# The norm of the next stage's first four token tiles moved into the stage before it, with new step orders

**Profiler page.** How to read it: one execution, slowest core, us unless ns; L and a number is a source line. 1 busy time by engine, 2 the same in 40 slices (tenths; PEclk the granted TensorE clock), 3 DMA queues, 4 the chain that set the end, 5 groups by cost and what they waited for, 6 DMA issues and landing times. The chain is left out here.

```text
span 2402.7 us, 32330 instructions
## 1 busy us (share of the span) xinstructions
PE 2284.1 (95%) x10960; PEld 1837.5 (76%) x10960; DVE 1172.4 (49%) x2052; ACT 993.2 (41%) x2592; POOL 858.6 (36%) x696
## 2 busy tenths in 40 slices
PE   7999999999999988998999997989999999998999
PEld 5888888888888876777877764667788777886887
DVE  6323223222223238985244453666676666765322
ACT  5534333434434336664365554643443334433000
POOL 3323131313223217772133321334444444442441
PEclk9999999999999999999999998999999999998999
DMA  4121010202011003211010003011101111101111
GB/s 152 37 57 45 31 57 17 70 4 74 17 57 44 13 24 100 80 44 40 14 27 27 27 1 119 1 60 44 39 28 39 35 35 32 34 18 35 53 48 39
DMA packets 54189, 103.17 MB, mean 43 GB/s; under 512 B 7392, under 2 KB 8928, under 8 KB 53984
## 3 DMA queue, kind: packets, MB, share of 16 engines
q1 hardware_dynamic: 48640, 86.67, 12.1%
q0 software_dynamic: 3024, 11.01, 1.5%
q10 hardware_dynamic: 2448, 4.52, 0.5%
HBM read 100.09 MB, written 2.10 MB: 43 GB/s over the span
## 5 line engine op out<-in xcount | busy, mean ns | idle before, releaser
L64 PE MATMUL ps<-l_wo_hi,l_heads_hi 128*128 128x512 f32 x608 | 248.6, 409 | 11.7 <-DVE l_heads_lo L2194 6.9
L64 PE MATMUL ps<-all_xn_hi,l_wq_hi 128*128 128x512 f32 x608 | 249.3, 410 | 0.0
L68 PE MATMUL ps<-all_xn_lo,l_wq_hi 128*128 128x512 f32 x608 | 240.3, 395 | 0.0
L67 PE MATMUL ps<-all_xn_hi,l_wq_lo 128*128 128x512 f32 x608 | 239.8, 394 | 0.0
L68 PE MATMUL ps<-l_wo_lo,l_heads_hi 128*128 128x512 f32 x608 | 238.6, 393 | 0.0
L737 POOL TENSOR_TENSOR l_probs<-l_probs,l_recip 128x512 f32<-128x512 f32 x64 | 66.7, 1042 | 481.2 <-DVE l_recip L1019 481.0
L67 PE MATMUL ps<-l_wo_hi,l_heads_lo 128*128 128x512 f32 x608 | 238.3, 392 | 0.0
L1009 DVE TENSOR_TENSOR l_probs<-ps,l_bias 128x512 f32<-128x512 f32 x64 | 44.3, 692 | 216.9 <-PE ps L809 216.8
L64 PEld LDWEIGHTS ps<-l_wo_hi,l_heads_hi 128*128 128x128 f32 x608 | 114.8, 189 | 38.4 <-DVE l_heads_lo L2194 8.8
L1512 POOL TENSOR_TENSOR l_q<-l_straight,l_crossed 128x512 f32<-128x512 f32 x64 | 82.7, 1293 | 151.5 <-DVE l_crossed L1736 150.9
L68 PEld LDWEIGHTS ps<-all_xn_lo,l_wq_hi 128*128 128x128 f32 x608 | 114.0, 188 | 27.8
(11 more groups left out here) (306 smaller groups left out, 5665.3 us busy)
## 6 DMA issues: line engine op xcount, KB each, us to landing
l_stage<-in_l_wq SPq DMA_DIRECT2D x76, 256.0 KB, 2.6
l_stage<-in_l_wo SPq DMA_DIRECT2D x76, 256.0 KB, 2.6
l_stage<-in_l_wv SPq DMA_DIRECT2D x43, 256.0 KB, 2.6
l_stage<-in_l_wk SPq DMA_DIRECT2D x43, 256.0 KB, 2.7
moe_stage<-in_experts SPq DMA_DIRECT2D x32, 256.0 KB, 2.6
glu_w<-in_glu_w POOLq DMA_DIRECT2D x14, 512.0 KB, 3.8
glu_scales<-in_glu_scale SPq DMA_DIRECT2D x7, 512.0 KB, 3.6
glu_stage<-in_glu_w POOLq DMA_DIRECT2D x7, 512.0 KB, 3.9
```

The source lines that it names most:

```text
L64: ins = nc.tensor.matmul(out, wh, xh, start=first, stop=False)
L67: nc.tensor.matmul(out, wl, xh, start=False, stop=False)
L68: return nc.tensor.matmul(out, wh, xl, start=False, stop=last)
```

**Starting point.**

| what | value |
|---|---|
| time, median of 3 (lowest to highest) | 2404.56 us (2404.3 to 2406.45) |
| the profiled execution: time / span | 2404.51 us / 2402.7 us |
| TensorE busy, matmuls | 2284.1 us (95%) |
| VectorE / ScalarE / GpSimd busy | 1172.4 / 993.2 / 858.6 us (49 / 41 / 36%) |
| HBM read over the span | 100.09 MB, 43 GB/s |
| granted TensorE clock, mean of the span | 0.986 |
| chain that ended last, traced back in part: TensorE | 8% of the span |

**Computes.**

```python
def reference(x, ctx_4096, ...):          # x: 8 x 128 x 512, float32
    x = x + _L0_xattn_ref(_layernorm(x), ctx_4096, mask, bias, ln_weight, w_q, w_k, w_v, w_out)
    x = x + _L0_ffn_ref(_layernorm(x), gate_q, gate_s, up_q, up_s, down_q, down_s)
    x = x + _L1_xattn_ref(_layernorm(x), ctx_4096, Wq, Wk, Wv, Wo)
    x = x + _L1_ffn_ref(_layernorm(x), W, bias, A, Bf, coeffs, scales)
    x = x + _L2_xattn_ref(_layernorm(x), ctx_4096, ctx_4096)
    x = x + _L2_ffn_ref(_layernorm(x), U, S, V)
    x = x + _L3_xattn_ref(_layernorm(x), ctx_4096, ctx_4096, mask, wq, wk, wv, wo)
    x = x + _L3_ffn_ref(_layernorm(x), gate_w, expert_w)
    return x

def _L0_ffn_ref(x, ...):                   # the gated product; Wg, Wu, Wd are int4 with group scales
    gate_score = jax.nn.silu(jnp.einsum('bsh,ih->bsi', x, Wg))
    intermediate = gate_score * jnp.einsum('bsh,ih->bsi', x, Wu)
    return jnp.einsum('bsi,hi->bsh', intermediate, Wd)
```

**Modification.**

- A new class `Scales` does the moments, roots and normed tiles for half of the token tiles. Steps J0 to J4 at the end of the first, gated, narrow, middle and last attention stages do this for tiles 0 to 3 of the next stage; the tile ring `G.h` and the moments are now shared by all stages. Each stage norms only tiles 4 to 7 itself, and TensorE may transpose tiles 0 to 3 at once.
- The gated product's first group has its own list, with the transposes between its banks (through the two output banks); its other groups have a new order.
- In the first stage, SyncE issues the loads of context, x, identity and norm weight between its loads of weights; before, ScalarE issued them.
- In the narrow attention, `wk` and `wq` come in pieces by tile of 128 rows, and a product waits for its own piece.
- The middle, narrow and last stages have new step orders at their start (and LAST_FIRST_GROUP throughout).

The diff, cut to its core (the reordered lists of the middle stage and of the last stage's first group are left out; J0 to J4 stand in the middle one too):

```diff
+class Scales:
+
+
+
+    def __init__(self, t, G, half):
+        self.nc, self.G, self.tiles = t.nc, G, range(half * HB, (half + 1) * HB)
+        self.cols = slice(half * HB, (half + 1) * HB)
+        self.stats_made = t.sem(f"stats_made{half}")
+        self.small, self.moments = t.sem(f"ln_small{half}"), t.sem(f"ln_moments{half}")
+        self.rooted, self.scaled = t.sem(f"ln_rooted{half}"), t.sem(f"ln_scaled{half}")
+        self.h_made = t.sem(f"ln_h_made{half}")
+
+    def vector_moments(self, v):
+        nc, G = self.nc, self.G
+        for tile in self.tiles:
+            last = nc.vector.bn_aggr(G.mean_var[:, tile, :], G.stats[:, tile, :])
+        last.then_inc(self.small, 1)
+        v.wait_ge(self.small, 1)
+        nc.vector.tensor_scalar(G.var_eps[:, self.cols], G.mean_var[:, self.cols, 1], EPS, None, ALU.add
+                                ).then_inc(self.moments, 1)
+
+    def scalar_root(self, a):
+        G = self.G
+        a.wait_ge(self.moments, 1)
+        self.nc.scalar.activation(G.root[:, self.cols], G.var_eps[:, self.cols], ACT.Sqrt).then_inc(self.rooted, 1)
+
+    def vector_scales(self, v):
+        nc, G = self.nc, self.G
+        v.wait_ge(self.rooted, 1)
+        nc.vector.reciprocal(G.rstd[:, self.cols], G.root[:, self.cols]).then_inc(self.small, 1)
+        v.wait_ge(self.small, 2)
+        nc.vector.scalar_tensor_tensor(out=G.shift[:, self.cols], in0=G.mean_var[:, self.cols, 0], scalar=-1.0,
+                                       in1=G.rstd[:, self.cols], op0=ALU.mult, op1=ALU.mult).then_inc(self.scaled, 1)
+
+    def scalar_normed(self, a, tile):
+
+        G = self.G
+        a.wait_ge(self.scaled, 1)
+        self.nc.scalar.activation(G.h[:, tile % HB, :], G.x[:, tile, :], ACT.Identity, bias=G.shift[:, tile:tile + 1],
+                                  scale=G.rstd[:, tile:tile + 1]).then_inc(self.h_made, 1)
+
+    def vector_ahead(self, v, n):
+
+        if n == 0:
+            v.wait_ge(self.stats_made, HB)
+            self.vector_moments(v)
+        elif n == 1:
+            self.vector_scales(v)
+
+    def scalar_ahead(self, a, n):
+        if n == 0:
+            self.scalar_root(a)
+        else:
+            self.scalar_normed(a, n - 1)
+
+
...
+    def __init__(self, t, G):
+        self.nc, self.G = t.nc, G
+        self.rest = Scales(t, G, 1)
+        self.odd_made = t.sem("ln_odd_made")
+        self.turned, self.hi_done, self.lo_done = t.sem("ln_turned"), t.sem("ln_hi_done"), t.sem("ln_lo_done")
...
+    def vector(self, v):
+        nc, G = self.nc, self.G
+        self.rest.vector_moments(v)
         for tile in range(B):
             cols = slice(tile * P, (tile + 1) * P)
+            if tile == 1:
+                self.rest.vector_scales(v)
+            if tile in (2, 4):
+                odd = tile + 3
+                v.wait_ge(self.turned, odd - HB + 1)
+                nc.vector.tensor_scalar(G.h[:, odd % HB, :], G.x[:, odd, :], G.mean_var[:, odd, 0:1],
+                                        G.rstd[:, odd:odd + 1], ALU.subtract, ALU.mult).then_inc(self.odd_made, 1)
             v.wait_ge(self.hi_done, tile + 1)
...
+    def scalar(self, a):
         nc, G = self.nc, self.G
         for tile in range(B):
+            if tile == 1:
+                self.rest.scalar_root(a)
+            if tile in (2, 3):
+                even = 2 * tile
+                a.wait_ge(self.turned, even - HB + 1)
+                self.rest.scalar_normed(a, even)
             a.wait_ge(self.turned, tile + 1)
             cols = slice(tile * P, (tile + 1) * P)
             nc.scalar.copy(G.xn[0][:, :, cols], G.ps[:, tile, :].rearrange("p (c t) -> p c t", c=C)
                            ).then_inc(self.hi_done, 1)
 
     def tensor(self, pe):
         for i in range(B):
+            if i >= HB:
+                pe.wait_ge(self.odd_made if i % 2 else self.rest.h_made, (i - HB) // 2 + 1)
             for c in range(C):
+                col = slice(c * P, (c + 1) * P)
+                last = self.nc.tensor.transpose(self.G.ps[:, i, col], self.G.h[:, i % HB, col], self.G.ident[:])
             last.then_inc(self.turned, 1)
...
+GLU_FIRST = (
+    "R0 X0 X1 X2 X3 B0 X4 B1 B2 B3 B4 X5 B5 B6 B7 B8 X6 B9 B10 B11 B12 B13 B14 X7 B15 S0 B16 B17 M0 B18 B19 B20 H0 "
+    "B21 B22 S1 B23 M1 B24 B25 B26 S2 B27 H1 B28 B29 B30 B31 M2 H2 S3 D0 W0 D1 ")
 GLU_GROUP = (
-    "<M3 B0 B1 B2 B3 B4 B5 <H3 <D2 B6 <D3 B7 B8 B9 B10 B11 B12 B13 B14 B15 B16 B17 B18 S0 B19 B20 M0 B21 B22 B23 H0 "
-    "S1 <D4 B24 M1 <D5 B25 H1 B26 S2 <D6 B27 M2 B28 B29 B30 B31 H2 <D7 D0 S3 W0 D1 ")
+    "B0 B1 <M3 B2 B3 <D2 B4 B5 B6 B7 B8 B9 B10 B11 <H3 B12 B13 <D3 B14 B15 B16 B17 M0 S0 B18 B19 B20 H0 B21 B22 B23 "
+    "<D4 B24 B25 S1 M1 B26 B27 <D5 B28 S2 B29 H1 S3 B30 <D6 M2 <D7 B31 W0 H2 D0 D1 ")
 GLU_END = (
-    "M3 D2 H3 D3 D4 D5 D6 D7 ")
+    "M3 D2 H3 D3 J0 D4 J1 J2 D5 J3 D6 J4 D7 ")
...
+                if kind == "X":
+                    if n >= HB:
+                        pe.wait_ge(rest.h_made, n - HB + 1)
+                    if n >= OUTS:
+                        pe.wait_ge(xn_out, n - OUTS + 1)
+                    for c in range(C):
+                        col = slice(c * P, (c + 1) * P)
+                        last = nc.tensor.transpose(turn_bank(n)[:, col], G.h[:, n % HB, col], G.ident[:])
+                    last.then_inc(xn_turned, 1)
+                elif kind == "B":
                     turn, u, i, hf, side, c = bank_of(p, n)
-                    if turn < 8:
-                        pe.wait_ge(norm.lo_done, max(HB, turn % BANKS + 1))
-                    if p == 0 and hf == 1:
-                        pe.wait_ge(norm.lo_done, B)
+                    if p == 0:
+                        pe.wait_ge(xn_out, HB * (hf + 1))
...
-            norm.scalar(a)
-            a.wait_ge(scale_in, 16)
             for p, kind, n in STEPS:
-                if kind == "B" and n % 2 == 0:
+                if kind == "R":
+                    rest.scalar_root(a)
+                elif kind == "X":
+                    if HB <= n + 1 < B:
+                        a.wait_ge(xn_turned, n + 1 - HB + 1)
+                        rest.scalar_normed(a, n + 1)
+                    a.wait_ge(xn_turned, n + 1)
+                    nc.scalar.copy(G.xn[0][:, :, n * P:(n + 1) * P], turn_bank(n).rearrange("p (c t) -> p c t", c=C)
+                                   ).then_inc(xn_hi, 1)
+                elif kind == "B" and n % 2 == 0:
                     turn, u, i, hf, side, c = bank_of(p, n)
                     a.wait_ge(multiplied, turn + 1)
+                    if turn == 0:
+                        a.wait_ge(scale_in, 16)
                     if u >= PARTS:
                         a.wait_ge(inner_out, u - PARTS + 1)
                     nc.scalar.activation(part[:, u % PARTS, side, c // 2, :], bank(turn), ACT.Identity, bias=G.zero[:],
                                          scale=gu_scale[:, i, side, c:c + 1]).then_inc(part_begun, 1)
+                elif kind == "J":
+                    ahead.scalar_ahead(a, n)
...
-                        tile_stats(nc, G, n)
+                        made = tile_stats(nc, G, n)
+                        if n < HB:
+                            made.then_inc(ahead.stats_made, 1)
...
-    "bQ2 bT0 aO2 bS2 bT1 bK3 bE2 bQ3 bN2 W4 bV1 W5 bT2 bS3 W6 bV2 bE3 bN3 W7 W8 aO3 W9 bT3 W10 bV3 bA0 W11 bA1 W12 "
+    "bQ2 bT0 aO2 bS2 bT1 bK3 bE2 bQ3 bN2 W4 bV1 W5 bT2 bS3 W6 bV2 bE3 bN3 W7 W8 aO3 W9 J0 bT3 W10 bV3 bA0 J1 J2 W11 bA1 J3 J4 W12 "
...
             for n in range(NY):
+                if n < C:
+                    sp.dma_start(ctx_raw(0, n), d["ctxT"][n][:, 0:HALF]).then_inc(ctx_in[n], 16)
                 (name, _), c = first_piece(n)
                 load(name, 0, c, n, n % STAGES)
+                if n == STAGES - 1:
+                    sp.dma_start(half_of(G.x, 0), d["x"][0:HB].rearrange("b p d -> p b d")).then_inc(x_in[0], 16)
+                    sp.dma_start(G.ident[:], d["ident"]).then_inc(ident_in, 16)
+                    sp.dma_start(ln_w[:], d["ln_w"].partition_broadcast(P)).then_inc(table_in, 16)
+                    sp.dma_start(half_of(v, 1), d["ctxT"][:, :, HALF:TOK].rearrange("c p t -> p c t")).then_inc(ctx_in[C], 16)
+                if n == 2 * STAGES - 1:
+                    sp.dma_start(half_of(G.x, 1), d["x"][HB:B].rearrange("b p d -> p b d")).then_inc(x_in[1], 16)
             sp.dma_start(mask_raw[:].bitcast(I32).rearrange("p (b k) -> p b k", b=B),
...
-            for c in range(C):
-                a.dma_start(ctx_raw(0, c), d["ctxT"][c][:, 0:HALF]).then_inc(ctx_in[c], 16)
-            a.dma_start(half_of(G.x, 0), d["x"][0:HB].rearrange("b p d -> p b d")).then_inc(x_in[0], 16)
-            a.dma_start(G.ident[:], d["ident"]).then_inc(ident_in, 16)
-            a.dma_start(ln_w[:], d["ln_w"].partition_broadcast(P)).then_inc(table_in, 16)
-            a.dma_start(half_of(v, 1), d["ctxT"][:, :, HALF:TOK].rearrange("c p t -> p c t")).then_inc(ctx_in[C], 16)
```

(82 more changed lines are left out.)

179 lines of the change are left out of this document (88 added, 91 removed), and 16 rows, old and new, of tables (LAST_FIRST_GROUP, MIDDLE).

**After the run.** New time over old: 0.9949, so faster.

| kernel | median | compared with the kernel before |
|---|---|---|
| before | 2404.56 us | |
| changed | 2392.68 us (2391.22 to 2393.49) | 0.9949, 95% interval 0.9936 to 0.9961 |

What follows compares the result with a forecast made beforehand. TensorE, busy 95% of the span, was taken to bound the kernel. Savings of 15 + 2 + 2 + 1 + 1 = 21 us, less 1 us for new collisions, gave 20 us: 2385 us, range 2374 to 2396 with 8 in 10.

Steps and rivals of the forecast that it cites:

- the five borders: TensorE's waits between stages: norming tiles 0 to 3 ahead saves 2.8 us at each of four, about 4 at the middle stage: 15 us.
- The middle stage: Border into the middle attention stage: about 4 us saved, as its wait was 2 us longer than the others.
- The entry into the gated product and the experts: First transpose to first bank: asking for four tiles, not eight, saves about 1 us; shorter moments as much in experts: 2 us.
- The new order of the gated product's groups: Of 8.7 us that the gated product's banks waited for VectorE, 4.1 in one piece, perhaps 2 us go.
- its way to the other side: Gated product's later groups: a wait like the 4.1 us one in each of six, 25 us lost against 15 won, 2415 us.
- The first loads: Kernel start: loads in order of need may take 1 us off the 9.6 us before the first matmul.
- The smaller pieces of keys: Loading keys in smaller pieces may save 1 us.
- The added steps of ScalarE: 16 added ScalarE steps run beside TensorE's products and cost about nothing.

**Why the prediction held, and where its sum was wrong.**

Forecast were 2385 us, 2374 to 2396, and faster with 93%. Measured were 2392.68 us. The time is inside the range and the direction is right; the sum promised 20 us and 11.9 came. The outcome is made of three parts that were each taken back alone: the norm ahead of the border (11.4 us won), a new order at the end of the narrow attention (9.9 won) and the new order of the gated product's later groups (9.3 lost), 12.0 us together.

**The main cause of the gain** is the norm of tiles 0 to 3 under the last products of the stage before. With it taken back alone, all orders kept, the kernel took 2404.08 us against 2392.68; that this is also the time of the kernel before is chance, as the other two parts nearly cancel. The forecast gave the five borders 15 us; TensorE's idle time there went from 29.5 to 14.0 us, 15.5 us less. The mechanism was right and the size nearly so: without the norm ahead the idle time was 27.2 us, so 13.2 us of the 15.5 are its work, and the kernel took 11.4 us more.

**The middle stage.** Its border shrank by 5.0 us and the stage behind it grew by 2.2. TensorE waited 3.7 us there for ScalarE to free a bank, because ScalarE's list has the exponential of freshly loaded keys in front. The forecast gave this border 4 us, because its wait was 2 us longer than the others, and did not ask what made it longer. It was the same exponential: in the kernel before it stood ahead of the first normed tiles, and with the norm gone from there TensorE waits for it one step later. Border and stage together gave 2.8 us. With the norm taken back alone they took 0.9 us more than in the changed kernel (a border of 5.2 us, and 1.9 us less behind it), so 1.8 of these 2.8 us come from the new order there.

**The entry into the gated product and the experts** was forecast to give 2 us. It gave next to nothing: from the first transpose to the first bank it took 6.5 us against 6.4, since TensorE then waited 2.5 us for the weights, whose loads start only behind the barrier (the first was issued at 895.80, 0.5 us after the first transpose); in the experts 9.3 against 9.5 us passed from the first transpose to the first gate product.

**The new order of the gated product's groups** was forecast to give 2 us, out of a wait of 4.1 us for VectorE. This is the step that failed: it costs. That wait stood in the first group, number 0, at 922.6 us; this group now has a list of its own. The wait shrank to 1.6 us there, but the transposes now stand between its banks, and from the stage's first transpose to the first bank of group 1 33.2 us passed, 32.4 before. Groups 2 to 5 took 28.6 us each against 26.9, the whole stage 7.6 us more. With the old order of those groups put back alone the kernel took 2383.3 us, 9.3 us less than the changed one. The mechanism is the one that the forecast named as its way to the other side, a wait in each group, at about 1.7 us a group instead of 4. In the traces, VectorE's operations on two SBUF tiles take 0.68 us alone and up to 5.1 us beside GpSimd's operations on SBUF. In the old order one of them, the product of gate and up of the last unit, stood so in each group and took 4.0 us; TensorE had two output products of the group before (tiles 2 and 3, D2 and D3) to do before it needed a bank that VectorE freed behind it. In the new order only D2 stands there, GpSimd's split begins 1.1 us later against the first bank (the split follows the last bank B31, and with the output product D7 no longer behind B31 less work of TensorE lies between), and a second instruction is stretched to 3.3 us.

Which words of the order carry the loss is not shown. With the low part of the last unit alone moved back early the kernel took 2405.9 us, with the gated unit's product alone moved back to the front 2395.3 us: both words came from the old order, and neither helped without the others. The places of D3 and D7 are the nearest candidates left, by argument; they were not run alone, and the new order also moves D4 to D6 and steps of the units between.

On this the Trainium skill, in "SBUF — State Buffer", section "SBUF: two separate sides", says that VectorE and GpSimd share a pair of ports as an exclusive lock, which a VectorE operation with two SBUF inputs takes against a GpSimd operation that reads SBUF, and that the loser is blocked for the whole instruction. This case's traces agree: in groups 2 to 5 the operation ended 0.55 us after GpSimd's second operation, whether it started 0.8 or 2.2 us after the group's first bank, and GpSimd's third took 2.6 to 2.7 us there, 2.4 in the last group of the changed kernel, where nothing stood in its way, while VectorE's operations with one input in PSUM kept to 0.67 to 0.75 us beside the same GpSimd work. Why it was passed over between GpSimd's first and second operation, and got in there in the last group, is open.

**The end of the narrow attention** is a step that the forecast lacked. The diff swaps a few words there, and with them alone put back the kernel took 2402.6 us, 9.9 us more (about 1.6 of it a longer wait for ScalarE, which there has the steps of the norm ahead between its own). Between the last score product and the last output product 33.2 us became 24.1: waits of TensorE for the low parts of the heads of 2.86 and 2.85 us shrank to one of 1.14, and the granted clock of the stretch rose from 0.90 to 1.00. TensorE's waits in this stretch add up to 9.1 us before and 3.7 after, so 5.4 of the 9.1 us are waits; the rest goes with a clock that no longer falls to 1.2 GHz (0.50 from 1456.7 to 1459.6 us before). That fall stood behind waits of 1.07 and 1.16 us which the changed kernel has too, without a fall, so what kept the clock up is not shown. The waits stood in the trace of before (total, times, longest):

```profile
PE ps L64 <- DVE l_heads_lo L2194: 6.9, 3, 2.9
```

So two errors nearly cancelled, and that the time fell into the range is luck: 9 us of gain that were not seen and 7.6 us of loss in place of 2 us of gain. Without the unseen gain the time is 2402.6 us, outside the range.

**The first loads** were forecast to give 1 us. The first matmul came 3.3 us earlier (6.3 against 9.6), and with the loads given back to ScalarE alone the kernel took 2391.9 us, no difference. By 56 us only 0.7 us of the lead was left against the kernel before, and the first stage ended 0.3 us later than there. **The smaller pieces of keys** were forecast at 1 us; no run undid them, and the narrow stage took 1.3 us longer from its first transpose to its first query product (76.5 against 75.2), with other orders too, so what the pieces are worth stays open. The new orders at the start of the narrow, middle and last stages were not run alone either. **The added steps of ScalarE** were counted as 16 and at no cost: ScalarE ran 2,598 instructions after and 2,592 before, as most of these steps had only moved, and was busy for 989.2 us against 993.2.

**What to carry to other kernels.**

Work that stands between a barrier and the first instruction of the bounding engine is worth up to its whole wait when it can be done under the last products of the stage before (13.2 us of waits and 11.4 us of time here); then look for the wait that ends second there, here a load that starts behind the barrier and a copy behind another operation in an engine's list. Where one border's wait is longer than the others, ask what makes it so before counting it as won. Read every line of a diff of orders against the waits at that place: the few words at the end of a stage were worth as much as the loss from the long list. An order that moves a VectorE operation on two SBUF tiles next to GpSimd's work is priced by the GpSimd operations that it has to wait out (3.3 to 5.1 us here), and not by its usual 0.68 us; moving one word of such an order at a time can be worse than both orders (2405.9 us against 2392.7 and 2383.3).

**What the runs showed of the hardware.**

- A VectorE product of two SBUF tiles of 128x512 took 0.68 us alone and 5.08 us beside two GpSimd products of 2.4 us each. It ended 0.55 us after the second of them. Starting it 1.4 us earlier did not end it earlier. In the last group it got in behind the first one (0.78 us in the changed kernel, 2.19 us where it started earlier), and GpSimd's second product took 2.85 us in place of 2.40.
- TensorE's clock fell to its lower level behind a wait of 2.0 us inside a busy stage (windows: 1.00, then 0.50, then 0.87), in the kernel with the low part of the last unit moved early. With waits of 0.9 and 2.0 us in each group the gated product took 227.1 us, start to start, against 211.9 with waits of 0.9 and 0.5; group 3 became 2.6 us longer and its waits only 1.3. With the gated unit's product at the front TensorE waited 1.8 us in each of five groups; the clock fell behind this wait in two of them, and these two took 29.7 us, the others 28.6: the same wait, and 1.0 us for the clock.
